# Feed forward weights and slot zeros issued in another place, and the third attention's projection split and moved

**Profile.** One profiled execution on the slowest core, in us unless ns is written; L12 is line 12 of the kernel. 1 busy time (PEld: TensorE's weight loads), 2 busy tenths in 40 slices (PEclk: granted clock), 3 DMA queues, 4 the chain that ended last, 5 costly groups with the idle time before them and its releaser, 6 DMA issues. The chain is left out here.

```text
span 2065.2 us, 25304 instructions
## 1 busy us (share of the span) xinstructions
PE 1622.7 (79%) x7694; PEld 1043.8 (51%) x7694; DVE 1171.1 (57%) x3083; ACT 771.3 (37%) x1457; POOL 344.3 (17%) x522
## 2 busy tenths in 40 slices
PE   4999954999985875888738813999899999975974
PEld 2666642555554552232224712566566566653674
DVE  4777734222225358877733236888888887854312
ACT  2444410111121106877701102856765575621100
POOL 1111100000000010111116252312222122203011
PEclk9999976999997897555559866999999999986998
DMA  4000002332301101988874530000000000003464
GB/s 174 1 0 0 0 20 73 90 88 89 90 1 32 38 8 23 170 151 157 149 301 156 184 104 6 1 1 0 1 1 0 1 1 1 0 0 129 157 236 143
DMA packets 177624, 143.25 MB, mean 69 GB/s; under 512 B 143004, under 2 KB 160252, under 8 KB 174460
## 3 DMA queue, kind: packets, MB, share of 16 engines
q1 hardware_dynamic: 164972, 82.72, 17.2%
q0 software_dynamic: 9328, 48.11, 6.6%
q10 hardware_dynamic: 3232, 11.40, 1.4%
HBM read 94.09 MB, written 14.55 MB: 53 GB/s over the span
## 5 line engine op out<-in xcount | busy, mean ns | idle before, releaser
L1484 POOL TENSOR_TENSOR rstdh<-veh,mhalf 128x4 f32<-128x4 f32 x136 | 137.8, 1013 | 600.8 <-DVE veh L1393 600.8
L2093 DVE TENSOR_REDUCE m<-psum 128x1 f32<-128x1024 f32 x128 | 154.6, 1221 | 45.1 <-PE psum L2009 42.7
L797 PE MATMUL psum<-xT,wgu 128*128 128x512 f32 x384 | 175.5, 601 | 5.0 <-DMA wd<-in_L_dn 5.0
L2053 ACT ACTIVATE pi<-psum,nb,sqt 128x1024 uint16<-128x1024 f32 x128 | 153.7, 1202 | 50.1 <-POOL nb L2071 49.1
L1326 ACT ACTIVATE qs<-qs,shift,rstdh 128x128 f32<-128x128 f32 x384 | 156.9, 483 | 17.9 <-POOL shift L1489 17.6
L175 PE MATMUL psum<-ident,norm 128*128 128x128 f32 x144 | 33.1, 419 | 144.4 <-DVE norm L225 125.3
L2009 PE MATMUL psum<-kT,qt 64*128 64x512 bf16 x256 | 129.9, 612 | 17.0 <-ACT pi L2053 11.1
L830 DVE TENSOR_TENSOR hT<-psum,silu 128x512 f32<-128x512 f32 x48 | 33.2, 691 | 187.2 <-ACT silu L820 187.2
L1376 DVE BATCH_NORM_STATS2 st<-qs 128x6 f32<-128x128 f32 x544 | 118.1, 279 | 12.1 <-ACT qs L1314 10.4
L299 PE MATMUL psum<-xT,wgu 128*128 128x512 f32 (+1 forms) x224 | 103.5, 617 | 25.3 <-DMA wgu<-in_L2s_gu 11.7
L1301 PE MATMUL psum<-L_wproj,attnT 128*128 128x256 f32 x512 | 114.7, 386 | 7.1 <-DVE attnT L1432 7.1
(11 more groups left out here) (318 smaller groups left out, 3095.9 us busy)
## 6 DMA issues: line engine op xcount, KB each, us to landing
wgu<-in_L_gu SPq DMA_DIRECT2D x30, 256.0 KB, 2.6
by_row<-L_comb SPq DMA_DIRECT2D x16, 384.0 KB, 4.2
L_wq<-in_L_wq SPq DMA_DIRECT2D x2, 2048.0 KB, 17.1
by_row<-L_comb SPq DMA_DIRECT2D x16, 256.0 KB, 4.3
L_wproj<-in_L_wproj ACTq DMA_DIRECT2D x1, 4096.0 KB, 31.4
L_outs<-xg SPq DMA_DIRECT2D x31, 128.0 KB, 1.7
wd<-in_L_dn SPq DMA_DIRECT2D x24, 128.0 KB, 2.5
L_wo<-in_L_wo ACTq DMA_DIRECT2D x1, 2048.0 KB, 13.5
```

Source lines behind the costliest of these rows:

```text
L797: last = nc.tensor.matmul(c.psum[:, 2 * half + side, :], wgu[:, u, k, side * P:(side + 1) * P], c.xT[:, k, half * HALF:(half + 1) * HALF], ...
L1484: one = g.tensor_tensor(rstd[:, b, :], ve[:, b, :], c.mhalf[:, 0:4], ALU.pow)
L2053: nc.scalar.activation(pi[:, h % RING2, :], c.psum[:, 2 * ((i * H + h) % 3):2 * ((i * H + h) % 3) + 2, :].rearrange("p b n -> p (b n)"), A ...
L2093: g.tensor_reduce(m[:, h:h + 1], c.psum[:, 2 * ((i * H + h) % 3):2 * ((i * H + h) % 3) + 2, :], XY, ALU.max).then_inc(max_ready, 1)
```

**Old kernel.**

| | us |
|---|---|
| median of 3 runs (lowest to highest) | 2075.97 (2069.44 to 2076.24) |
| the profiled execution, time | 2066.92 |
| the profiled execution, span | 2065.2 |
| TensorE busy (share of the span) | 1622.7 (79%) |
| VectorE busy | 1171.1 (57%) |
| ScalarE busy | 771.3 (37%) |
| GpSimd busy | 344.3 (17%) |
| ScalarE, exponentials of the third attention (L2053, 128 of them): busy / idle before them | 153.7 / 50.1 |

**Task.**

```
x = x + tanh(g_xattn[l]) * attention_l(layernorm(x), ctx)
x = x + tanh(g_ffn[l])   * feed_forward_l(layernorm(x))
```

**Modification.** The first two chunks of the feed forward's weights are issued by a new class, `FfnWeights`, in front of the layer norm; `ffn` fetches the chunks from the third on. In the third feed forward the slot zeros and these weights are issued ahead of the last attention's weights, which follow as `meanwhile()`. In the third attention Z moves from behind head 7 to behind head 5 on ScalarE, Y from behind head 8 (whole) to behind heads 9 and 10 (one half of the sum each) on TensorE, and F from behind head 9 to behind head 12 on VectorE.

```diff
+class FfnWeights:
+    def __init__(self, c, st, gu, dn, f):
+        ...
+        with c.nc.Block() as block:
+            @block.sync
+            def _(sp):
+                for b in range(2):
+                    sp.dma_start(self.wgu[:, b], gu[b]).then_inc(self.gu_in[b], 16)
+                    sp.dma_start(self.wd[:, b], dn[b]).then_inc(self.dn_in[b], 16)
...
-                with sp.Fori(0, chunks // unroll) as i:
+                with sp.Fori(1, chunks // unroll) as i:
...
 def ffn1(c):
...
+        early = FfnWeights(c, st, c.dram["L1_gu"], c.dram["L1_dn"], P)
         layernorm(c, c.resid, c.norm, c.xT, clear=acc)
         loads.finish()
-        ffn(c, c.dram["L1_gu"], c.dram["L1_dn"], P, c.xT, acc, scaled=True)
+        ffn(c, early, c.xT, acc, scaled=True)
...
-def ffn2(c):
+def ffn2(c, meanwhile=None):
...
         slots_zeroed = clear_slots(c, st, "L2", tiles)
+        early = FfnWeights(c, st, d["L2s_gu"], d["L2s_dn"], 88)
+        if meanwhile is not None:
+            meanwhile()
...
 def ffn3(c):
...
         slots_zeroed = clear_slots(c, st, "L3", tiles)
+        early = FfnWeights(c, st, d["L3s_gu"], d["L3s_dn"], 128)
...
 def attn3(c, before):
...
-        loads = Loads(c, w)
+        begun = []
         if before is not None:
-            before(c)
+            before(c, lambda: begun.append(Loads(c, w)))
+        loads = begun[0] if begun else Loads(c, w)
...
 def order2():
-    pe, at = [], {"5": "", "6": "W'", "8": "Y'"}
+    pe, at = [], {"6": "W'", "9": "Y0'", "10": "Y1'"}
...
-    extra = {"3": "J' L", "5": "O'", "10": "I K", "9": "F'"}
+    extra = {"3": "J' L", "5": "O'", "10": "I K", "12": "F'"}
...
-        "act": order(" ".join("X" + h + (" Z'" if h == "7" else "") for h in heads)),
+        "act": order(" ".join("X" + h + (" Z'" if h == "5" else "") for h in heads)),
...
-                def project(i, _):
-                    pe.wait_ge(ot_stored, i + 1)
-                    for k in range(KC):
-                        last = nc.tensor.matmul(c.psum[:, 7, HID:2 * HID], oT[:, k, :], wp[:, k, :], start=k == 0,
-                                                stop=k == KC - 1)
-                    last.then_inc(y_ready, 1)
+                def project(i, k):
+                    if k == 0:
+                        pe.wait_ge(ot_stored, i + 1)
+                    last = nc.tensor.matmul(c.psum[:, 7, HID:2 * HID], oT[:, k, :], wp[:, k, :], start=k == 0,
+                                            stop=k == KC - 1)
+                    if k == KC - 1:
+                        last.then_inc(y_ready, 1)
```

More of the change, by code:

```diff
@@ L245, in _, with ffn @@
                     act_store_transposed(c, act, dstT, transposed, stored)
[L250 to L260, removed]
+class FfnWeights:
+    def __init__(self, c, st, gu, dn, f):
+        self.gu, self.dn, self.f = gu, dn, f
+        self.gu_in = [c.sem(st, f"gu_in{b}") for b in range(2)]
+        self.dn_in = [c.sem(st, f"dn_in{b}") for b in range(2)]
+        self.wgu = c.sb(st, "wgu", [P, 2, KC, 2 * f])
+        self.wd = c.sb(st, "wd", [f, 2, dn.shape[2]])
+        with c.nc.Block() as block:
[4 more added lines that the diff above has]
+                    sp.dma_start(self.wd[:, b], dn[b]).then_inc(self.dn_in[b], 16)
+def ffn(c, early, xT, acc, scaled=False, beside=None):
+    nc, gu, dn, f, wgu, wd, gu_in, dn_in = c.nc, early.gu, early.dn, early.f, early.wgu, early.wd, early.gu_in, early.dn_in
+    chunks, unroll = gu.shape[0], 2
     with ExitStack() as st:
-        gu_in = [c.sem(st, f"gu_in{b}") for b in range(2)]
-        dn_in = [c.sem(st, f"dn_in{b}") for b in range(2)]
         gu_ready, act_ready, h_ready, dn_ready, acc_done = (c.sem(st, n) for n in (
             "gu_ready", "act_ready", "h_ready", "dn_ready", "acc_done"))
-        wgu = c.sb(st, "wgu", [P, 2, KC, 2 * f])
-        wd = c.sb(st, "wd", [f, 2, wdn])
         sg = c.sb(st, "silu", [f, 2, HALF])
@@ L901, in scatter @@
                 pool.wait_ge(x_in, 16)
-            ffn(c, *shared, c.xT, acc, beside=scatter)
+            ffn(c, shared, c.xT, acc, beside=scatter)
             turned, stored = c.sem(st, "turned"), c.sem(st, "stored")
@@ L1073, in ffn2 @@
         router2(c, weight, put, get, widx)
-        sparse_ffn(c, "L2", 2, 88, K, tiles, 4, put, get, widx, weight, (d["L2s_gu"], d["L2s_dn"], 88), acc,
+        sparse_ffn(c, "L2", 2, 88, K, tiles, 4, put, get, widx, weight, early, acc,
                    slots_zeroed)
@@ L1087, in ffn3 @@
         router3(c, put[:, :, 0], widx, tiles)
-        sparse_ffn(c, "L3", 4, 128, 1, tiles, 3, put, put, widx, None, (d["L3s_gu"], d["L3s_dn"], 128), acc,
+        sparse_ffn(c, "L3", 4, 128, 1, tiles, 3, put, put, widx, None, early, acc,
                    slots_zeroed)
```

**Predicted.** It took the third attention to be bound by its tight ring and TensorE, 23.15 us busy of 27 a tile, with a DMA floor near 23 us. Sum: 2076 - 16 - 4 = 2056 us, range 2040 to 2067.

**Outcome.** Run time went down by 1.2%.

| | before | after |
|---|---|---|
| median, us (lowest to highest, 4 runs each) | 2076.1 (2069.44 to 2083.55) | 2049.09 (2044.02 to 2055.37) |
| ratio, 95% interval | | 0.9881 (0.9856 to 0.9906) |
| span of the profiled execution, us | 2065.2 | 2044.7 |
| granted clock over the span | 0.855 | 0.855 |

The account below looks back on a forecast made before the run.

Parts of the forecast that it names:

- its two terms: Third attention, about 2 us a tile over 8 tiles, 16 us faster; feed forwards together 4 us faster.
- the ring of scores, maxima and exponentials: Third attention: each head's steps pass over three score buffers, so a TensorE delay was claimed to reach ScalarE undiminished.
- The attention's term, 16 us: Third attention: about 2 us saved in each of 8 tiles by storing the transpose earlier and halving the projection.
- the projection's wait for the stored transpose: Third attention: TensorE's 1.92 us stand before the projection was claimed to go, with the store two heads earlier.
- its 2.08 us of products: Third attention's projection: claimed to stay on TensorE, 23.15 us busy of 27, in two halves of about 1.04 us.
- the transposing transfers: Third attention: DMA engines 0.85 busy, a floor near 23 us a tile, which the new 25 us does not touch.
- the clock: Third attention: granted clock of 0.50 (1.2 GHz), expected to stay.
- The feed forwards' term, 4 us faster: 0.7 us net in the second feed forward and, assumed, the last; 3 us in the third; together 4 us.
- What the early issues win: Feed forwards: 2.8 us saved at the second's first product, assumed likewise in the last; 5 us at the third's scatter.
- What they cost: Feed forwards: four issues now stand before each layer norm, claimed to make it 2.1 us later.
- the forecast's price: Feed forwards: about 0.53 us for each issue ahead of a layer norm.

**Why the total was right and one of its two terms was not.**

The kernel got faster by 1.2% (ratio 0.9881, 0.9856 to 0.9906; 2076.1 to 2049.1 us) mainly because the third attention's projection no longer stalls the ring of scores, maxima and exponentials. With the new order of the third attention alone the kernel took 0.9919 of the time before (0.9898 to 0.9939), about 17 of the 25 us that the ratio stands for. The rest is not where it was forecast.

**The attention's term, 16 us: right.** The forecast was that the projection's wait for the stored transpose (1.92 us a tile) goes and its 2.08 us of products stay on the path. The wait stood in seven of the eight tiles, not in all. The stage went from 289.3 to 272.0 us, a tile from 27.32 to 25.07, and ScalarE's idle time ahead of its 128 exponentials from 50.1 to 34.1 us. With the store put back to its old place a tile took 25.87 us; with the projection undivided 25.15: the earlier store (0.80 us) and the later places of projection and addition (1.45 us, not taken apart) did it, and the split next to nothing. That the 2.08 us stay whole was a little too strict: without half of the products a tile was 0.77 us shorter for 1.20 us of products taken away. That the transposing transfers were no limit at 25 us was right, and so was the clock: 0.50, the 1.2 GHz level, in every tile before and after.

**The feed forwards' term, 4 us faster: wrong in the stages.** The forecast was that weights and zeros issued earlier spare the first products and the scatter their waits, and cost each layer norm 2.1 us. What the early issues win was sized well: from layer norm to first product 13.65 to 10.87 us in the second feed forward and 29.87 to 27.15 in the last, from layer norm to scatter 35.18 to 30.40 in the third; 2.8, 2.7 and 4.8 us. What they cost was not: the forecast took 0.53 us an issue, from issues that stood behind nothing large. Behind the 2 MB of slot zeros in the same queue seven of the eight issues took 1.2 to 2.3 us, and the layer norms were 2.2, 6.0 and 5.8 us later. Cost less gain is -0.6, +1.2 and +3.1 us: by these times 3.7 us slower instead of 4 us faster. With the weights issued in front of the zeros the last feed forward's layer norm waited 4.53 us instead of 8.17, 2.2 us more than before, which shows the cause and agrees with the forecast's price where nothing large stands ahead. The whole times do not resolve these few us: the early issues alone gave 7.2 us (ratio 0.9965, 0.9950 to 0.9980), and empty blocks alone, without any transfer moved, 5.2 us (0.9975, 0.9958 to 0.9993).

**What made up for it was not in the forecast at all.** The last attention, whose loop is not touched, fell from 612.4 to 600.3 us. About half of that is idle time of VectorE, the other half goes with the granted clock. In the kernel with the early issues alone it took 602.7 us, in that with the new order alone 613.1 us; and in the kernel before with empty blocks put where the issues would stand, and no transfer moved, 602.6 us. At the start of six of the eight turns of the attention's loop VectorE stood 2.8 to 3.1 us before its first copy, after the change 1.7 to 2.0 us, and in the kernels that issue inside the layer norm's block not at all: 17.4, 11.0 and 0 us in all, so 6.4 of the 12.1 us. The empty blocks alone brought the 1.7 to 1.9 us, so no transfer need be moved for it. What the additional blocks change ahead of the loop is where its program lies; that this is what the loop reacts to is the likely reading, and no run gives the addresses. Runtime: NRT & Kernel Launch, section Instruction fetch mechanics, in the Trainium skill says that a taken branch to a target outside the small window of instructions held must first fetch it. The trace agrees in kind: an instruction queue moved two packets in such an idle time before, one after, and over the six turns 31 packets in both kernels but a single one where the idle time is gone. That the loop's body lies over one boundary of such a window more or less is not shown.

Each turn also shows the clock. The windows of the last two of the six turns of the kernel before, then of the last three of the changed one; columns: stretch, its length, busy us of PE, PEld, DVE, ACT and POOL, granted clock, DMA share, GB/s:

```profile
1659.35:1730.75 71.40, 66.16 (x290) 44.79 (x289) 58.57 (x179) 44.74 (x90) 15.49 (x24) 0.98 0.00 1
1730.75:1799.41 68.66, 64.49 (x291) 43.81 (x289) 58.58 (x179) 43.15 (x88) 15.49 (x24) 1.00 0.00 1
```

```profile
1565.07:1633.69 68.62, 64.49 (x291) 43.77 (x289) 58.70 (x178) 44.62 (x90) 15.51 (x24) 1.00 0.00 1
1633.69:1704.21 70.52, 66.17 (x291) 44.92 (x289) 58.71 (x178) 44.79 (x90) 15.51 (x24) 0.98 0.00 1
1704.21:1771.57 67.36, 64.49 (x291) 43.77 (x289) 58.71 (x178) 43.22 (x89) 15.51 (x24) 1.00 0.00 1
```

A turn with a mean granted clock of 0.98 has 1.7 us more of TensorE than one with 1.00. Before, five of these six turns had such a dip, after, two. Three dips fewer, at 1.7 us each, are an estimated 5 us, which with the 6.4 us of idle time makes up nearly all of the 12.1. The turns without a dip that answer to each other, the last of each group, differ by 1.30 us, the idle time's 3.06 less 1.75. Why the dips fall as they do stays open: they also came and went between kernels without the idle time. With the zeros on ScalarE's queue five of the six turns were at 0.95 to 0.98, and the stage took 612.0 us as before the change; with all issues inside the layer norm's block none was, and it took 592.9 us.

The last feed forward was 8.5 us longer in the profile after; 3.1 us are its late layer norm less what its first product won, the rest goes with the clock: the stretch behind the shared products took 131.6 us at 0.88 instead of 125.8 us at 0.94. In the second profile of the changed kernel, with 0.94 there as before, the stage was 204.7 us instead of 210.0.

So the total came out near the forecast of 2056 us partly by luck: the attention's term was right, and an omitted gain (6.4 us of idle time in the last attention) nearly covered a cost that was taken too low. What the clock gave the last attention it took from the last feed forward; over the span it was 0.855 in both profiles.

**What to carry to other kernels.**

Before a transfer is issued earlier, ask what stands ahead of it in its queue: the price of an issue is that of the place, 0.4 us on a free queue, 1.2 to 20 us for the next issues behind 2 MB in rows of 1 KB, and a block of issues in front of a layer norm delays everything behind it; put the issues into the block that computes, and large loads where nothing must end soon. In a ring without slack, move the consumer until its input has long been ready: that gave 17 us, cutting it up gave nearly nothing. Before a gain of half a per cent is put down to a change, look at the stages that it does not touch, compare their granted clock, and run the kernel before with empty blocks of the same number.

**What the runs showed of the hardware that was not expected.**

- A DMA issue is not a fixed price: SyncE took 0.33 to 0.43 us on a free queue, 1.16 to 2.25 us for each of the three or four issues next behind 2 MB of zeros, and 19.96 us for the one next behind the same zeros with ScalarE's loads beside them; with some 12 MB of loads on one queue the issue of a few hundred bytes took up to 11.72 us.
- Empty blocks far ahead of a loop changed six of its eight turns by 1.1 us on VectorE, without an instruction of the loop being changed; packets of an instruction queue lie in that idle time, 31 over the six turns, and one where the loop runs without it.
- With the same loop, the last attention took 612.0 us without any such idle time in one kernel and 592.9 us in another: the granted clock was at 0.95 to 0.98 in five of its six inner turns, or at 1.00 in all.
- The DMA share of a window can be about 1 without being a limit: a tile with 0.98 took 25.07 us, and with half the projection left out 24.30 us, at 1.02 in a window of 24 us.
